# Moving 16 sums of down-weight slabs from the front of a fused layer into its gate and up stage

### Which function is being tuned?

```python
def weight_quant(w):
    scale = 1.0 / jnp.clip(jnp.mean(jnp.abs(w)), EPS)
    wq = jnp.clip(jnp.round(w * scale), -1.0, 1.0) / scale
    return w + jax.lax.stop_gradient(wq - w)
...
gate = bitlinear(x, w_gate)          # act_quant(x) times ternary w_gate, 8192 x 2048
up = bitlinear(x, w_up)              # the same with w_up
intermediate = jax.nn.silu(gate) * up
return h_bitlinear(intermediate, w_down)   # Hadamard, act_quant, ternary w_down
...
xn = _layernorm(x, axis=-1)
s = _L0_attn_ref(xn, ...)            # norm, q, shared k and v, softmax, Wout, norm
g = _silu(_L0_ffn_ref(xn, w_gate, w_up, w_down))
x = x + s * g
```

### Which lines change?

Eight sums fewer are made in the norms (24 slabs instead of 32) and eight fewer in the queries (20 instead of 28). N1 falls from 148 to 132, KD (the slabs of down that the front sums) from 20 to 4, and ND (those that gate and up load and sum) rises from 44 to 60. OT, the step of the down threshold, goes from 27 to 31. So gate and up sum 60 slabs in 31 steps instead of 44 in 27, and make 56 slabs of down ternary in 31 steps instead of 35. The lists derived from these numbers follow by themselves.

```diff
-SL_A, SL_B, SL_C, SL_D = 32, 28, 64, 24
+SL_A, SL_B, SL_C, SL_D = 24, 20, 64, 24
 N1 = SL_A + SL_B + SL_C + SL_D
 KD = N1 - NSL
 ND = 64 - KD
-OT = 27
+OT = 31
 NKEEP, NRING = 6, 3
```

### What does the profiler show before the change?

The page is one execution under the profiler, slowest core; times in us unless marked ns, Lnnn a source line. Parts: engine busy times, 40 slices in busy tenths (PEclk is TensorE's granted clock), DMA queues, the critical chain, the costliest instruction groups (busy, mean ns, idle before and its releaser), DMA issues.

```text
span 2317.7 us, 32440 instructions; the slowest of 8 cores (2304.2 to 2317.7 us)
## 1 busy us (share of the span) xinstructions
PE 2053.5 (89%) x11204; PEld 1014.0 (44%) x11204; DVE 1496.7 (65%) x1448; ACT 1352.4 (58%) x1337; POOL 62.4 (3%) x119
## 2 busy tenths in 40 slices
PE   3446988999899799999999999999965898999995
PEld 2334445666544344444444444444422344444442
DVE  6854556666634566666679888888847566566640
ACT  5756548999865576666657666666634333333320
POOL 0000000000000000000000000000000011111010
PEclk8667998999999899999999999999987999999997
DMA  8998978999776688887759788888839444444311
GB/s 235 258 271 292 247 262 247 281 294 304 257 274 216 245 307 292 298 300 294 287 174 301 260 299 298 298 301 300 303 136 308 129 123 128 127 128 118 100 59 42
DMA packets 147839, 544.39 MB, mean 235 GB/s; under 512 B 11232, under 2 KB 76896, under 8 KB 95328
## 3 DMA queue, kind: packets, MB, share of 16 engines
q1 hardware_dynamic: 137264, 487.80, 62.0%
q0 software_dynamic: 10416, 54.53, 10.0%
HBM read 501.39 MB, written 58.72 MB: 242 GB/s over the span
## 4 chain that ended last, share of the span: by engine, by line
PE 75%; DMA 9%; ACT 6%; DVE 5%; issue 4%; ACTq 0%; DVEq 0%; SPq 0%; POOL 0%; POOLq 0%
PE pg L534 19%; PE pu L534 19%; PE pd L534 17%; PE pwo L534 5%; DMA wraw<-WgT 4%; PE psS L534 4%; ACT attnU L1212 4%; PE pav L534 4%; PE pz L534 2%; PE pzw L534 2%; DMA z1r<-z_scr 2%; PE qp L534 1%; DMA xt<-x_own 1%; PE kvp L534 1%; DMA wkv<-WkvG 1%
## 5 line engine op out<-in xcount | busy, mean ns | idle before, releaser
L534 PE MATMUL pg<-iaT,wt 128*128 128x512 bf16 x2048 | 455.3, 381 | 15.9 <-DVE wt L960 15.9
L534 PE MATMUL pu<-iaT,wt 128*128 128x512 bf16 x2048 | 454.2, 380 | 0.0
L960 DVE SCALAR_TENSOR_TENSOR wt<-wraw,thrB,wsg 128x2048 fp8e4<-128x2048 f32 x128 | 295.3, 2347 | 33.9 <-ACT wsg L1243 33.9
L534 PEld LDWEIGHTS pg<-iaT,wt 128*128 128x128 fp8e4 x2048 | 201.0, 98 | 259.5 <-issue 19.8
L534 PEld LDWEIGHTS pu<-iaT,wt 128*128 128x128 fp8e4 x2048 | 200.7, 98 | 242.7 <-issue 2.2
L1212 ACT ACTIVATE attnU<-psS,ksc 128x1024 bf16<-128x1024 f32 x256 | 263.1, 1112 | 10.2 <-PE psS L534 8.0
L1243 ACT ACTIVATE wsg<-wraw,thrB 128x2048 bf16<-128x2048 f32 x128 | 249.7, 1993 | 9.5 <-POOLq L277 4.3
L534 PE MATMUL pd<-wd,y2T 128*128 128x512 fp8e4 x1024 | 227.8, 380 | 0.0
L1250 ACT CAST yhi<-yv 128x1024 bf16<-128x1024 f32 x64 | 66.9, 1045 | 240.3 <-DVE yv L1016 240.3
L534 PE MATMUL pd<-wd8k,y2T 128*128 128x512 fp8e4 x768 | 177.9, 389 | 14.5 <-ACT sil L1297 11.0
L867 DVE TENSOR_REDUCE wabs<-wraw 128x1 f32<-128x2048 f32 x78 | 175.6, 2277 | 20.9 <-DMA wraw<-WuT 16.7
(11 more groups left out here) (152 smaller groups left out, 2320.4 us busy)
## 6 DMA issues: line engine op xcount, KB each, us to landing
wraw<-WgT SPq DMA_DIRECT2D x126, 1024.0 KB, 10.7
wraw<-WuT SPq DMA_DIRECT2D x126, 1024.0 KB, 9.6
wdraw<-WdT SPq DMA_DIRECT2D x85, 1024.0 KB, 9.6
z_scr<-z1st SPq DMA_DIRECT2D x64, 512.0 KB, 7.4
z1r<-z_scr SPq DMA_DIRECT2D x64, 512.0 KB, 5.4
wraw<-WdT SPq DMA_DIRECT2D x20, 1024.0 KB, 7.9
xt<-x_own SPq DMA_DIRECT2D x8, 1024.0 KB, 7.7
wq<-WqG POOLq DMA_DIRECT2D x4, 2048.0 KB, 20.8
```

Source lines behind the costliest of these rows:

```text
L534: return tensor.matmul(out, w, x, start=start, stop=stop, skip_group_check=skip)
L960: vector.scalar_tensor_tensor(wt[:, oc % 2, mi, :, :], wraw[:, sl, :], thrB[:, mi:mi + 1], wsg[:, mi, :], ALU.is_gt, ALU.min, saturate=Fal ...
```

### What were the times without the change?

| | |
|---|---|
| time, median of 3 runs | 2321.05 us (2317.44 to 2591.71) |
| profiled execution, its time | 2319.2 us |
| profiled execution, span of the slowest core | 2317.7 us |
| TensorE matmul busy | 2053.5 us (89%) |
| VectorE busy | 1496.7 us (65%) |
| ScalarE busy | 1352.4 us (58%) |
| mean DMA rate | 235 GB/s |
| chain that ended last | PE 75%, DMA 9%, ACT 6%, DVE 5% |

### What did the forecast say?

The prediction took loads to limit the norms and hold the queries, and TensorE to fill gate and up. Its terms, -20 (norms) - 18 (queries) + 3 (gate and up) = -35 us, gave 2286 us, range 2264 to 2316.

### Faster or slower?

New time over old: 0.9975, so close to no change.

The changed kernel takes 2314.95 us (median, lowest 2312.49) against 2320.64 us of the kernel before in the same comparison: a ratio of 0.9975, 95% interval 0.9964 to 0.9985. So it is faster by about 6 us, where 35 were forecast. In a few executions four of the cores ran at a lower granted clock (0.83 to 0.84 instead of 0.95 in one of the changed kernel, which took 2573 us); the medians count these, the ratios do not.

What follows compares the result with a forecast made beforehand.

Steps and rivals of the forecast that it cites:

- The norms: Front before the queries: limited by loads; 8 slabs fewer are 27 us at 315 GB/s, of which 20 us are gained.
- The queries: Query products held by slab loads; only the 23 us above TensorE's 118 can be had, 18 us are taken.
- its floor at 118 us: Queries: 32 steps, each with 16 products of 3.45 us and transposes of 0.22, need about 118 us of TensorE.
- Gate and up: The stage that gets the 16 slabs back, with TensorE already full: only 3 us of stalls expected.
- The first part: Gate and up's first part: a step moves 4.65 MB in 14.7 us, 317 GB/s, where it moved 298.
- The second: Gate and up's second part: the rate rises from 288 GB/s towards 310.
- VectorE would still have time: Gate and up: extra ternary work costs VectorE about 0.5 us a step; it is busy 173 of 200 us.
- the lead of the loads: Gate and up: slabs land 7 to 10 us after issue and are asked for about a step ahead.

### Why was the prediction right about the sign and wrong about the size?

The forecast was 2286 us from a sum of -20 (norms) - 18 (queries) + 3 (gate and up); measured were 2314.95 us against 2320.64, ratio 0.9975 (0.9964 to 0.9985), 6 us of 35.

**The main cause** of the measured outcome: eight sums fewer shortened the queries, where slabs held TensorE, by 16 us; eight fewer in the norms gave only 3, because other things pace them; and gate and up, where all 16 came to lie, grew by 11, because with 56 down slabs made ternary in 31 steps instead of 35 some of their loads no longer land before ScalarE needs them. With only the queries' eight sums moved and the threshold left in its step the kernel took 2303 us against 2316 (ratio 0.9950). With only the threshold four steps later it was slower by 11 us (1.0048).

**The norms: this step failed.** The prediction took the norms as limited by loads, from a DMA share of 0.98 and three slab loads in the chain, turned 8.4 MB at 315 GB/s into 27 us and took 20 of them. Measured: 2.9 us in the full change, and about 3 with the norms' sums moved alone (ratio 0.9992, 0.9981 to 1.0004). What paces them is a chain of one block in series: 12.3 to 12.6 us a block in the first half, and 9.7 us in the second (moments 2.4, square root and scales, transposed copy 1.2, product 3.6, copy). Between the halves stands a load of x issued at 127 us. On the four slower cores it took about 29 us before and still 28 to 30 with the change, and a block waits about 10 us for it, so the end of the norms moved by 1.2 us there. This load is the part in which the prediction was right that loads matter: with 24 sums fewer in the norms, 25 MB, it landed after 11 to 12 us. But even then the first query product came only 12 us earlier, not the 80 us that 25 MB take at 315 GB/s, and a block still took 9.7 us. Why the first 8 slabs fewer leave that load as long as it was stays open. The sign was in the page before: between 145 and 215 us no engine was near full (TensorE 31.5 of 70 us, VectorE 32.9, ScalarE 40.6), which fits a chain in series as well as a lack of bytes, and the sum priced only the bytes.

**The queries: right.** The prediction said that slabs held TensorE there, put its floor at 118 us and the gain at 18. Measured were 15.8 us, 15.6 with the queries' sums moved alone; the queries then last 123 us, and TensorE is busy 40.00 of 40 us in their middle.

**Gate and up: this step failed too.** The first part was forecast at 317 GB/s and moved 317 without a gap. The second was put at 310 GB/s and, with the first, at 3 us of stalls, since VectorE would still have time and slabs would be asked for about a step ahead. Measured: 311 to 315 GB/s and 11.2 us lost, almost all in the second part; the threshold four steps later, with no sum moved, cost 9.3 us of gate and up by itself. VectorE indeed had time: with half the bytes of each down slab in the second part, and the same instructions, gate and up took 943.2 us again instead of 955.4, with VectorE busy 181 of 200 us. What failed is the lead of the loads. A down slab has a ring of three buffers, its load is issued only when VectorE has used the buffer, and in the changed kernel such a load stands in the chain of waits for all of its 7.8 us, right behind VectorE's work on the buffer (2.27 us) and ahead of ScalarE's next. ScalarE takes its work in order, so the silu and the signs behind it come late as well.

The loss lies in single steps and not in the mean. The stretched steps of the changed kernel are almost all at the end of three steps in a row with two ternary slabs each, or right behind; the kernel before, which takes two and one by turns, has none there. With all 16 sums moved and the threshold left in step 27, six steps have three sums; the steps right behind these six, and no others by more than 0.2 us, were longer than before, gate and up took 19.4 us more, and the whole gain was gone (ratio 1.0001).

Mean rates do not sort the traces. Over 200 us TensorE had no gap at 324 GB/s (core 6 of the changed kernel, 980 to 1180 us, DMA share 0.93), and it had gaps at 291 GB/s (its core 1, 1300 to 1500 us, busy 196.9 us, share 0.89). So no threshold of bandwidth follows from these runs. How much of the loss a deeper ring, an earlier issue or an even spread of the slabs would save was not tried; 60 sums in 30 steps, for one, would be two in each.

The Trainium skill, page "DMA: Bandwidth & Descriptors", section "Where 436 GB/s comes from", puts the limit of one core for transfers between HBM and SBUF at about 358 GB/s. No stretch of 200 us of gate and up read here comes up to that: the highest is 329 GB/s (all 16 sums moved, threshold in step 27, core 4 from 820 to 1020 us), and TensorE waited in stretches far below it.

### What carries over to other kernels?

A share of 0.98 of the DMA engines says that bytes flow, not that bytes are the limit: before pricing a removed load by bytes, work out what one unit of the stage takes without it, engine by engine and also as the chain of one unit in series. When work is moved into a stage that a matmul fills, write down for every step how many loads it needs and how long before its use each can be issued, and look at the fullest steps, not at the mean; moving a deadline inside the stage changes the density on both sides of it. Look at the cores that end last: a gain that the others have doesn't shorten the kernel. Move only the part of the work that shortens something: here 8 of the 16 sums gave more than all 16 (ratio 0.9950 against 0.9975).

### What did the runs show of the hardware that was not expected?

- Neither the rate nor the DMA share told whether TensorE would have gaps. Over 200 us of gate and up it had none at 317 GB/s (share 0.92) and at 314 (share 0.97, core 7 of the kernel with 8 sums in the norms), and it had them at 313 (share 0.96) and at 291 (share 0.89).
- Landing times grow with the bytes that are moved, even where TensorE has no gap: the median of an up slab's load in 1400 to 1600 us was 14.2 us on core 1 and 13.5 on core 5 in the kernel before, 16.5 and 15.7 in the changed one, and 11.8 and 12.3 with half the down bytes. Core 5 before, then core 1 of the changed kernel:

```profile
wraw<-WuT SPq DMA_DIRECT2D x14, 1024.0 KB, 13.5
```

```profile
wraw<-WuT SPq DMA_DIRECT2D x13, 1024.0 KB, 16.5
```

- The load of `wq`, which turns float32 into bfloat16 on its way, took 17 to 23 us for 2 MB written in the norms; beside the first of them an x load took 15 to 18 us even with 24 sums fewer in the norms, where the three x loads before it took 5 to 7. That the one causes the other was not tried.
